# One full-precision q, k, v product in the local layers, small rotary tables, an end in halves and a new order, in an eight-core attention kernel

## The chip, the cores and the metric

The kernel runs on the 8 cores of one Trainium2 chip. Each core works on two of the sixteen sequences, and the cores exchange nothing. The time of a run is that of the slowest core, in microseconds (us). The engines are TensorE (PE, with PEld for its weight loads), VectorE (DVE), ScalarE (ACT), GpSimd (POOL) and SyncE (SP), which issues the DMAs.

## The reference, cut to what matters

The input x has the shape (16, 512, 128). One causal attention layer (16 query heads over 4 key groups, head size 8, rotary position code), between layernorms and with a residual, is followed by two local layers, again between layernorms and with a residual:

```python
x = x + layernorm(causal_attention(layernorm(x)))      # rotary: xe*cos - xo*sin, xe*sin + xo*cos
x = x + layernorm(two_local_layers(layernorm(x)))

def local_layer(x, ...):                               # DIM 128, 8 heads of 64, window 64
    h = shift_token(x)
    q, k, v = split(h @ wqkv, 3)                       # (512, 128) @ (128, 1536)
    q, k = l2norm(q) * qs, l2norm(k) * ks
    q, k = rotary_xpos(q, k)
    x = x + local_attention(q * 8, k, v) @ wo          # each window sees itself and the one before
    h = layernorm(shift_token(x)) * lg + lb
    a, g = split(h @ w1 + b1, 2)                       # 128 -> 2 * 341
    return x + (a * gelu(g)) @ w2 + b2
```

## The kernel before

Everything is kept in on-chip memory from the first load to the last store. Each of a core's two sequences (b = 0 and 1) is four tiles of 128 tokens. The work is cut into some 1100 small tasks, named `name:arg:layer:sequence`, with the PSUM bank that a task fills behind it. All of them stand in one written table, `ORDER`; every engine walks this table and runs the tasks that are its own (`walk`), so the table alone sets each engine's order. Between engines a task waits on semaphores whose counts are worked out from the table (`to_fill`, `to_read`, `until_read`). A task whose name ends in `_v` is one that ACT or POOL could do and that the table gives to DVE. PSUM has two double banks (pa, pb) and four single ones (s0 to s3).

The program goes through these stages, the two sequences half a stage apart. In the causal layer, scores are made once to find each row's maximum (`causal_scores` L1201 and L1204 on PE, `causal_row_max` L913 on DVE) and once more, transposed, for the exponential (`causal_scores_t` L1223, `causal_exp` L721). At its start `causal_rope_sin` (L882, DVE) and `causal_rope_cos` (L619, POOL) turn q and k by tables that hold each angle once for each of the 20 heads.

In a local layer, `project_qk` and `project_v` (`product3`, L1281 to L1283) form q, k and v of a tile. Weights and stream are each cut into a rounded part (float32r: `split_high` L737, `h` L752) and the rest (`split_low` L937, `low` L973), and three products of rounded operands are added in PSUM. ACT then squares q and k (L763), DVE sums the squares (`square_sums` L977) and turns q and k (`rope` L995 to L997). POOL or DVE adds the crossed part (`rope_add` L529, `rope_add_v`), `newton` (L346 to L348) makes the inverse norms after all four tiles, POOL or DVE multiplies by them (`scale` L540, `scale_v`), PE transposes (L1304). Then come scores (L1329), row maximum (L1009), exponential (L788), `weigh` (L545), transposes (L1339), copies to SBUF (L1014, L1024, L1028, L1032 on DVE, L695, L756, L767, L771 on ACT), values (L1351), the output product (L1360), and the gated layer: `gate` and `hidden` (L1378), `product` (L1096), `down` (L1393, in the last layer L1400 and L1402).

At the end, `down` of the last layer gathers all four tiles in one single bank. DVE takes their statistics (`last_variance` L838 to L844), ACT a first guess of the inverse root (L684, L686), DVE one Newton step (`last_rstd`), then for each half of the tiles `last_finish` (L1127, L1133) and SP the store.

## Time and profile before

| what | us |
|---|---|
| median of 3 runs (320.23 to 320.74) | 320.56 |
| the profiled execution, whole | 321.25 |
| its span on the slowest core (core 2) | 319.5 |
| spans of the eight cores | 311.9 to 319.5 |
| busy: PE | 277.3 (87%) |
| busy: DVE | 268.9 (84%) |
| busy: ACT | 188.5 (59%) |
| busy: POOL | 138.3 (43%) |

The span is the time from the first to the last instruction of the profiled core. An engine's busy time is the time in which at least one of its instructions was under way; on PE the instructions are pipelined and overlap, so that the sum over a line's instructions is more than the time they take. The mean granted clock of TensorE is 0.957 of full speed on this core.

### The profile page before, as it was taken

The numbers are of one execution on the slowest core, as the hardware profiler recorded it, in microseconds if no ns is written. First come the engines' busy times: TensorE is split into PE (matmuls) and PEld (weight loads), VectorE is DVE, ScalarE is ACT, GpSimd is POOL, SyncE is SP. The second block draws the span as 40 slices with busy tenths as digits, with TensorE's granted clock in tenths as the row PEclk, the third lists the DMA queues.
The fourth block names the chain that finished last, engine by engine and source line by source line (L and its number), as shares of the span: only waits on it lengthen the run. The fifth ranks groups of instructions, "written<-read, shape, count | busy, mean of one in ns | idle before, by whom it ended". The sixth has DMA issues, their size and how long they took to land.

```text
span 319.5 us, 6680 instructions; the slowest of 8 cores (311.9 to 319.5 us)
## 1 busy us (share of the span) xinstructions
PE 277.3 (87%) x2438; PEld 189.5 (59%) x2438; DVE 268.9 (84%) x559; ACT 188.5 (59%) x519; POOL 138.3 (43%) x262
## 2 busy tenths in 40 slices
PE   2549999999999995898998999998787789999980
PEld 1537766676655662865756766455565567675750
DVE  4698999779688999989999886789999999475746
ACT  2131776537567983359768895362576579865430
POOL 6130063354347496902977341006798862130000
PEclk9966999999999999599999999999799999999995
DMA  4595000000000000003122000000040500000002
GB/s 95 168 250 225 2 1 3 2 0 0 2 3 0 1 2 0 0 3 64 54 50 67 2 3 2 0 2 1 0 115 2 117 1 4 2 3 1 0 2 66
DMA packets 4832, 10.51 MB, mean 33 GB/s; under 512 B 448, under 2 KB 3264, under 8 KB 4544
## 3 DMA queue, kind: packets, MB, share of 16 engines
q1 hardware_dynamic: 4800, 10.08, 11.9%
q8 instruction: 20, 0.33, 0.4%
q14 instruction: 12, 0.10, 0.1%
HBM read 5.88 MB, written 0.52 MB: 20 GB/s over the span
## 4 chain that ended last, share of the span: by engine, by line
PE 55%; DVE 25%; issue 5%; ACT 4%; POOL 3%; DVEq 0%; ACTq 0%
PE psum L1201 8%; PE psum L1223 6%; PE psum L1378 6%; PE psum L1236 5%; PE psum L1153 5%; PE psum L1351 4%; DVE local_own L995 4%; PE psum L1360 4%; PE psum L1339 4%; DVE ss L977 3%; PE psum L1204 2%; ACT local_own L788 2%; DVE local_own L540 2%; DVE crossed_qk L996 2%; PE psum L1329 2%
## 5 line engine op out<-in xcount | busy, mean ns | idle before, releaser
L721 ACT ACTIVATE causal_own<-psum 128x512 f32<-128x512 f32 x80 | 43.7, 602 | 21.5 <-PE psum L1223 21.0
L913 DVE TENSOR_REDUCE causal_own<-psum 128x2 f32<-128x768 f32 (+3 forms) x44 | 48.1, 1123 | 6.4 <-PE psum L1204 6.0
L788 ACT ACTIVATE local_own<-psum,neg_max 128x128 f32<-128x128 f32 x128 | 45.4, 386 | 8.9 <-DVE neg_max L1009 8.8
L529 POOL TENSOR_TENSOR local_own<-local_own,crossed_qk 128x512 f32<-128x512 f32 x28 | 36.4, 1316 | 27.3 <-DVE crossed_qk L997 27.3
L545 POOL TENSOR_TENSOR local_own<-local_own,rden 128x512 f32<-128x512 f32 x20 | 23.5, 1187 | 42.8 <-DVE rden L1062 42.8
L611 POOL TENSOR_TENSOR idle<-idle 128x1 f32<-128x1 f32 x80 | 16.8, 211 | 54.2 <-ACT causal_own L721 54.1
L540 POOL TENSOR_TENSOR local_own<-local_own,rs 128x512 f32<-128x512 f32 x25 | 29.2, 1189 | 7.6 <-DVE rs L348 6.6
L1201 PE MATMUL psum<-causal_kT,causal_qT 128*128 128x256 f32 (+3 forms) x128 | 31.7, 356 | 0.0
L1153 PE MATMUL psum<-ident,causal_own 128*128 128x128 f32 x120 | 21.0, 311 | 11.7 <-DVE causal_own L906 5.8
L1223 PE MATMUL psum<-causal_qmT,causal_kT 128*128 128x384 f32 (+3 forms) x128 | 31.1, 348 | 0.0
L633 POOL TENSOR_SCALAR_AFFINE_SELECT causal_own<-causal_own 128x256 f32<-128x256 f32 (+1 forms) x80 | 28.9, 362 | 0.0
L788 ACT ACTIVATION_READ_ACCUMULATOR local_own<-psum,neg_max 128x1 f32 x128 | 28.8, 225 | 0.0
L1281 PE MATMUL psum<-w_high,h_high 128*128 128x512 f32 x48 | 22.3, 465 | 5.9 <-DVE crossed_qk L997 2.3
L1223 PEld LDWEIGHTS psum<-causal_qmT,causal_kT 128*128 128x128 f32 x128 | 19.9, 189 | 10.3 <-issue 6.6
L763 ACT ACTIVATE sq<-psum 128x1024 f32<-128x1024 f32 x16 | 16.4, 1026 | 14.3 <-PE psum L1283 13.9
L1153 PEld LDWEIGHTS psum<-ident,causal_own 128*128 128x128 f32 x120 | 15.6, 160 | 15.5 <-DVE causal_own L906 6.3
L1009 DVE TENSOR_REDUCE neg_max<-psum 128x8 f32<-128x1024 f32 x16 | 19.5, 1217 | 5.1 <-PE psum L1329 5.0
L1304 PE MATMUL psum<-ident,local_own 128*128 128x128 f32 x128 | 19.4, 296 | 4.7 <-POOL local_own L540 2.6
L1236 PE MATMUL psum<-causal_own 128*32 128x384 f32 (+3 forms) x256 | 23.2, 443 | 0.0
L1378 PE MATMUL psum<-local_own,w_centred 128*128 128x512 f32 (+1 forms) x48 | 23.1, 597 | 0.1
L695 ACT COPY local_own<-psum 128x512 f32<-128x512 f32 x28 | 16.1, 601 | 10.7 <-PE psum L1339 6.3
L1201 PEld LDWEIGHTS psum<-causal_kT,causal_qT 128*128 128x128 f32 x128 | 18.8, 197 | 5.0 <-issue 3.5
(154 smaller groups left out, 612.2 us busy)
## 6 DMA issues: line engine op xcount, KB each, us to landing
local_own<-local_own SPq DMA_DIRECT2D x4, 512.0 KB, 4.4
ffn<-local_ffn SPq DMA_DIRECT2D x2, 793.5 KB, 14.0
w_raw<-local_w SPq DMA_DIRECT2D x2, 768.0 KB, 12.6
local_own<-local_own SPq DMA_DIRECT2D x4, 384.0 KB, 5.6
tabs<-tab SPq DMA_DIRECT2D x2, 512.0 KB, 13.1
x<-x SPq DMA_DIRECT2D x2, 256.0 KB, 5.4
out<-local_own SPq DMA_DIRECT2D x4, 128.0 KB, 1.9
cos<-cos SPq DMA_DIRECT2D x1, 320.0 KB, 7.8
```

Of the source, the lines that this page charges most:

```text
L529: eng.tensor_tensor(qk[b][:, i, which], qk[b][:, i, which], crossed_of(i, l, b)[:, which], ALU.add).then_inc(roped[on_vector("rope_add", n ...
L540: eng.tensor_tensor(a, a, factor, ALU.mult).then_inc(scaled[on_vector("scale", n, l, b)], 1)
L545: eng.tensor_tensor(probs[b][:, h % 4], probs[b][:, h % 4], rden[b][:, h, :].rearrange("p (i a) -> p i a", a=1).to_broadcast([P, TT, P]), ...
L633: pool.affine_select(out=a, in_=a, compare_op=ALU.is_ge, fill=0.0, base=0, pattern=[[0, len(columns)], [1, P]], channel_multiplier=-1).the ...
L721: act.activation(probs_c[b][:, f % SLOTS], bank, ACT.Exp, scale=SCALE1).then_inc(read, 1)
L788: last = act.activation(probs[b][:, h % 4, i, :], bank[:, a, i * P:(i + 1) * P], ACT.Exp, bias=neg_max[b][:, h, i:i + 1], accum_out=sums[b ...
L913: dve.tensor_reduce(qpack[b][:, i, js[0]:js[-1] + 1, two, NEG_MAX].rearrange("p j g -> p g j"), bank[:, :, 0:len(js) * w].rearrange("p g ( ...
L1153: last = pe.transpose(bank[:, t * P:(t + 1) * P], src(t), ident[:])
L1201: pe.matmul(bank[:, a, n * w:(n + 1) * w], qT_c[b][:, j, i * P:(i + 1) * P], kT_c[b][:, 2 * a + gp, 0:w], start=(n == 0), stop=False, skip ...
L1223: last = pe.matmul(bank[:, col:col + T - s * P], kT_c[b][:, g, s * P:(s + 1) * P], qmT[b][:, j % 2, s * P:T], start=True, stop=True)
L1236: last = pe.matmul(bank_of[which][ROWS * g:ROWS * (g + 1), s * P:T], v_c[b][:, s, g, :], probs_c[b][:, slot, col:col + T - s * P], start=( ...
L1378: pe.matmul(bank[0:r, :], w1c[:, l, half, c * P:c * P + r], h2[b], start=True, stop=True).then_inc(full, 1)
```

## The change

- **The product.** Every q, k or v tile of the local layers is one float32 product of the unrounded stream and weights (`product_of`, L1269 in the kernel after) in place of three products of rounded parts. `split_high`, `split_low`, `h` and `low` go: 2 copies of 1536 columns and 8 of 256 on ACT, as many subtractions on DVE. The product waits for the stream itself.
- **The tables.** `cos` and `sin` of the causal layer hold 8 numbers per token instead of 160, and are read repeatedly for each head. The two loads shrink from 320 KB each to 16 KB each.
- **The end.** In the last layer the four tiles of `down` lie in a double bank, two in each half. The last of the three chunks is a task of its own for each half (`last_down`), and `last_variance`, `last_seed` and `last_rstd` run for each half. `last_finish` is as before.
- **The order.** The table is written anew from its first line to its last. By its names, DVE gets 4 more `rope_add` (8 instead of 4), 2 more `scale` (9 instead of 7), 1 `weigh` fewer and 3 copies fewer, while POOL gets 4 `rope_add` and 2 `scale` fewer and 1 `weigh` more.

```diff
@@ -76,169 +76,169 @@
 PAIR_BANKS, SINGLE_BANKS = ("pa", "pb"), ("s0", "s1", "s2", "s3")
 
 OWN_STEPS = {"causal_variance": 3, "causal_rstd": 3, "causal_divide": 1, "newton": 3,
-             "variance": 2, "rstd": 3, "last_variance": 3, "last_rstd": 3}
+             "variance": 2, "rstd": 3, "last_variance": 3, "last_rstd": 3, "last_finish": 1}
 
 
 ORDER = """
-causal_x_turn:0:0:0:s0 causal_center:0:0:0:s1 causal_x_turn:0:0:1:s2 causal_variance:0:0:0 causal_seed:0:0:0 causal_copy_w:0:0:0
+causal_x_turn:0:0:0:s0 causal_variance:0:0:0 causal_seed:0:0:0 causal_copy_x:0:0:0 causal_center:0:0:0:s1 causal_copy_w:0:0:0
...
@@ -355,7 +355,7 @@
-    lay = lambda a: np.tile(a, (1, QK1 // DH1)).reshape(TT, P, QK1).transpose(1, 0, 2).astype(np.float32)
+    lay = lambda a: a.reshape(TT, P, DH1).transpose(1, 0, 2).astype(np.float32)
...
-        cos, sin = sb("cos", [P, TT, QK1]), sb("sin", [P, TT, QK1])
+        cos, sin = sb("cos", [P, TT, DH1]), sb("sin", [P, TT, DH1])
-        w_high = sb("w_high", [D, DEPTH, 3 * INNER], F32R)
-        with nc.sbuf_tensor("w_raw", [D, DEPTH, 3 * INNER], F32) as w_raw:
-            pass
-        w_low = sb("w_low", [D, DEPTH, 3 * INNER], F32R)
+        w = sb("w", [D, DEPTH, 3 * INNER])
+        def last_tile(which, t):
+            return bank_of[which][:, t // 2, t % 2 * P:(t % 2 + 1) * P]
@@ -615,8 +616,10 @@
-                cols = PARTS[part]
-                pool.tensor_tensor(turned[b][:, :, cols], qkv[b][:, :, cols], cos[:, :, cols], ALU.mult).then_inc(rope_step[b][part], 1)
+                heads_of = lambda a: a[b][:, :, PARTS[part]].rearrange("p i (n d) -> p i n d", d=DH1)
+                of = heads_of(qkv)
+                pool.tensor_tensor(heads_of(turned), of, cos[:].rearrange("p i (a d) -> p i a d", a=1).to_broadcast([P, TT, of.shape[2], DH1]),
+                                   ALU.mult).then_inc(rope_step[b][part], 1)
@@ -732,24 +735,9 @@
-            def split_high(l, b, arg):
-                act.wait_ge(w_loaded[l], 16)
-                act.copy(w_high[:, l], w_raw[:, l]).then_inc(high_split[l], 1)
-            def h(l, b, half):
-                act.wait_ge(edges_made, B)
-                if half == 0:
-                    act.wait_ge(half_made[b], l + 1)
-                elif l == 0:
-                    until_read(act, "causal_u_turn", 0, 0, b)
-                else:
-                    until_read(act, "down", 0, l - 1, b)
-                act.copy(h_high[b][:, some(half)], u[:, b, some(half)]).then_inc(h_made[b][half], 1)
...
@@ -877,9 +867,11 @@
-                pick = lambda a, e: a[:, :, PARTS[part]].rearrange("p i (n e) -> p i n e", e=2)[:, :, :, e]
+                pick = lambda a, e: a[:, :, PARTS[part]].rearrange("p i (n c e) -> p i n c e", c=DH1 // 2, e=2)[:, :, :, :, e]
+                wave = lambda e, n: sin[:].rearrange("p i (a c e) -> p i a c e", a=1, e=2)[:, :, :, :, e].to_broadcast([P, TT, n, DH1 // 2])
-                    dve.tensor_tensor(pick(crossed[b], e), pick(qkv[b], 1 - e), pick(sin[:], e), ALU.mult).then_inc(rope_step[b][part], 1)
+                    of = pick(qkv[b], 1 - e)
+                    dve.tensor_tensor(pick(crossed[b], e), of, wave(e, of.shape[2]), ALU.mult).then_inc(rope_step[b][part], 1)
@@ -932,10 +924,6 @@
-            def split_low(l, b, arg):
-                dve.wait_ge(high_split[l], 1)
-                dve.tensor_tensor(w_low[:, l], w_raw[:, l], w_high[:, l].bitcast(F32), ALU.subtract).then_inc(low_split[l], 1)
@@ -966,11 +954,6 @@
-            def low(l, b, half):
-                dve.wait_ge(h_made[b][half], l + 1)
-                tokens = some(half)
-                dve.tensor_tensor(h_low[b][:, tokens], u[:, b, tokens], h_high[b][:, tokens].bitcast(F32), ALU.subtract).then_inc(h_low_made[b][half], 1)
@@ -1109,33 +1092,38 @@
-            def last_variance(l, b, arg):
-                step = steps(dve, "last_variance", 0, l, b)
-                bank, _ = to_read(dve, "down", 0, DEPTH - 1, b)
-                statistics(step, stats[b], mv[b], var4[b][:], lambda t: bank[:, t * P:(t + 1) * P])
-            def last_rstd(l, b, arg):
-                step = steps(dve, "last_rstd", 0, l, b)
-                dve.wait_ge(last_seeded[b], 1)
-                rsqrt_from(dve, step, rstd4[b][:], seed4[b][:], var4[b][:], tmp4[b][:])
+            def last_variance(l, b, half):
+                step = steps(dve, "last_variance", half, l, b)
+                if half:
+                    to_read(dve, "down", 0, DEPTH - 1, b)
+                else:
+                    dve.wait_ge(first_down[b], 1)
+                which, _ = flow.at("down", 0, DEPTH - 1, b)
+                two = slice(2 * half, 2 * half + 2)
+                statistics(step, stats[b][:, two], mv[b][:, two], var4[b][:, two], lambda t: last_tile(which, 2 * half + t))
+            def last_rstd(l, b, half):
+                step = steps(dve, "last_rstd", half, l, b)
+                dve.wait_ge(last_seeded[b], half + 1)
+                two = slice(2 * half, 2 * half + 2)
+                rsqrt_from(dve, step, rstd4[b][:, two], seed4[b][:, two], var4[b][:, two], tmp4[b][:, two])
             def last_finish(l, b, half):
-                bank, read = to_read(dve, "down", 0, DEPTH - 1, b)
+                step = steps(dve, "last_finish", half, l, b)
+                which, _ = flow.at("down", 0, DEPTH - 1, b)
-                    last = dve.tensor_scalar(y[b][:, t, :], bank[:, t * P:(t + 1) * P], mv[b][:, t, 0:1], rstd4[b][:, t:t + 1],
+                    last = dve.tensor_scalar(y[b][:, t, :], last_tile(which, t), mv[b][:, t, 0:1], rstd4[b][:, t:t + 1],
-                done, count = (first_normal[b], 1) if half == 0 else (read, flow.at("down", 0, DEPTH - 1, b)[1] + 1)
-                last.then_inc(done, 1)
-                dve.wait_ge(done, count)
-                dve.tensor_tensor(y[b][:, two], y[b][:, two], x1[:, b, two], ALU.add).then_inc(added[b], 1)
+                step(last)
+                last = dve.tensor_tensor(y[b][:, two], y[b][:, two], x1[:, b, two], ALU.add)
+                last.then_inc(added[b], 1)
...
@@ -1276,28 +1264,33 @@
-            def product3(bank, full, l, b, i, o):
+            def product_of(bank, full, l, b, i, o):
-                pe.matmul(bank, h_high[b][:, t], w_high[:, l, cols], start=True, stop=False)
-                pe.matmul(bank, h_high[b][:, t], w_low[:, l, cols], start=False, stop=False)
-                last = pe.matmul(bank, h_low[b][:, t], w_high[:, l, cols], start=False, stop=True)
+                product = pe.matmul(bank, u[:, b, t], w[:, l, cols], start=True, stop=True)
-                    last.then_inc(full, 1)
+                    product.then_inc(full, 1)
             def prepared(l, b, i):
-                pe.wait_ge(h_low_made[b][i // (TT // 2)], l + 1)
-                pe.wait_ge(low_split[l], 1)
+                half = i // (TT // 2)
+                pe.wait_ge(edges_made, B)
+                pe.wait_ge(w_loaded[l], 16)
+                if half == 0:
+                    pe.wait_ge(half_made[b], l + 1)
+                elif l == 0:
+                    until_read(pe, "causal_u_turn", 0, 0, b)
+                else:
+                    until_read(pe, "down", 0, l - 1, b)
             def project_v(l, b, i):
-                product3(bank, full, l, b, i, 2)
+                product_of(bank, full, l, b, i, 2)
             def project_qk(l, b, i):
-                product3(bank[:, 0], None, l, b, i, 0)
-                product3(bank[:, 1], full, l, b, i, 1)
+                product_of(bank[:, 0], None, l, b, i, 0)
+                product_of(bank[:, 1], full, l, b, i, 1)
@@ -1391,17 +1384,29 @@
+                    if c == HC - 1:
+                        last.then_inc(filled[which], 1)
                 else:
-                    tiles = [(slice(t * P, (t + 1) * P), bank_of[which][:, t * P:(t + 1) * P]) for t in range(TT)]
-                        for t, (tokens, to) in enumerate(tiles):
-                            pe.matmul(to, carried[b][:, tokens], ident[:], start=(t == 0), stop=False, skip_group_check=True)
-                    for tokens, to in tiles:
-                        last = pe.matmul(to, hid[b][r, c, tokens], w2(l, c)[r], start=False, stop=(c == HC - 1), skip_group_check=True)
-                if c == HC - 1:
-                    last.then_inc(filled[which], 1)
+                        for t in range(TT):
+                            pe.matmul(last_tile(which, t), carried[b][:, t * P:(t + 1) * P], ident[:], start=(t % 2 == 0), stop=False,
+                                      skip_group_check=True)
+                    for t in range(TT):
+                        pe.matmul(last_tile(which, t), hid[b][r, c, t * P:(t + 1) * P], w2(l, c)[r], start=False, stop=False,
+                                  skip_group_check=True)
+            def last_down(l, b, half):
+                c = HC - 1
+                until_read(pe, "hidden", c, l, b)
+                which, _ = flow.at("down", 0, l, b)
+                r = slice(0, chunk(c))
+                for t in range(2 * half, 2 * half + 2):
+                    last = pe.matmul(last_tile(which, t), hid[b][r, c, t * P:(t + 1) * P], w2(l, c)[r], start=False, stop=True,
+                                     skip_group_check=True)
+                last.then_inc(filled[which] if half else first_down[b], 1)
```


Three places of the new order, on DVE. The first is the rotation of sequence 0 at the start (L882 is L874 in the kernel after; `128x4x16` is k, `128x4x64` is q). Before:

```order
L872 SCALAR_TENSOR_TENSOR causal_own<-psum,rstd_0,causal_bias_sb 128x192 x2
L882 TENSOR_TENSOR causal_own<-causal_own,sin 128x4x16 x2
L882 TENSOR_TENSOR causal_own<-causal_own,sin 128x4x64 x2
L888 TENSOR_TENSOR causal_own<-causal_own 128x4x32
L903 CAST causal_own<-causal_own 128x16x8
L905 COPY causal_own<-causal_own 128x16x8
L906 TENSOR_TENSOR causal_own<-causal_own 128x16x8
L888 TENSOR_TENSOR causal_own<-causal_own 128x4x128
L903 CAST causal_own<-causal_own 128x64x8
L905 COPY causal_own<-causal_own 128x64x8
L906 TENSOR_TENSOR causal_own<-causal_own 128x64x8
```

After:

```order
L862 SCALAR_TENSOR_TENSOR causal_own<-psum,rstd_0,causal_bias_sb 128x192 x2
L874 TENSOR_TENSOR causal_own<-causal_own,sin 128x4x64 x2
L880 TENSOR_TENSOR causal_own<-causal_own 128x4x128
L895 CAST causal_own<-causal_own 128x64x8
L897 COPY causal_own<-causal_own 128x64x8
L898 TENSOR_TENSOR causal_own<-causal_own 128x64x8
L874 TENSOR_TENSOR causal_own<-causal_own,sin 128x4x16 x2
L880 TENSOR_TENSOR causal_own<-causal_own 128x4x32
L895 CAST causal_own<-causal_own 128x16x8
L897 COPY causal_own<-causal_own 128x16x8
L898 TENSOR_TENSOR causal_own<-causal_own 128x16x8
```

q is now turned and packed ahead of k.

The second is the end of the norms of sequence 1 in layer 0 (`newton` is the three rows with `seeds`; the row `local_own<-local_own,crossed_qk` is `rope_add_v`, `local_own<-local_own,rs` is `scale_v`). Before:

```order
L1001 TENSOR_SCALAR ss<-ss 128x64
L1032 COPY local_own<-psum 128x512
L346 TENSOR_TENSOR tmp<-seeds 128x64
L347 SCALAR_TENSOR_TENSOR tmp<-tmp,ss 128x64
L348 SCALAR_TENSOR_TENSOR rs<-tmp,seeds 128x64
L1009 TENSOR_REDUCE neg_max<-psum 128x8
L540 TENSOR_TENSOR local_own<-local_own,rs 128x512
L995 TENSOR_TENSOR local_own<-psum,tabs 128x1024
L996 TENSOR_TENSOR crossed_qk<-psum,tabs 128x16x32
```

After:

```order
L984 TENSOR_SCALAR ss<-ss 128x64
L530 TENSOR_TENSOR local_own<-local_own,crossed_qk 128x512
L346 TENSOR_TENSOR tmp<-seeds 128x64
L347 SCALAR_TENSOR_TENSOR tmp<-tmp,ss 128x64
L348 SCALAR_TENSOR_TENSOR rs<-tmp,seeds 128x64
L541 TENSOR_TENSOR local_own<-local_own,rs 128x512
L992 TENSOR_REDUCE neg_max<-psum 128x8
L978 TENSOR_TENSOR local_own<-psum,tabs 128x1024
L979 TENSOR_TENSOR crossed_qk<-psum,tabs 128x16x32
L980 TENSOR_TENSOR crossed_qk<-psum,tabs 128x16x32
```

One `rope_add_v` stands now ahead of `newton`, and `scale_v` ahead of the row maximum.

The third is the end of the program (`mv` and `var_1` are statistics, `rstd_0` and `rstd_1` the inverse roots of the two sequences). Before:

```order
L844 TENSOR_SCALAR var_1<-mv 128x4
L1127 TENSOR_SCALAR local_own<-psum,mv,rstd_0 128x128 x2
L1133 TENSOR_TENSOR local_own<-local_own,x 128x256
L1127 TENSOR_SCALAR local_own<-psum,mv,rstd_0 128x128 x2
L1133 TENSOR_TENSOR local_own<-local_own,x 128x256
L346 TENSOR_TENSOR tmp_1<-seed_1 128x4
L347 SCALAR_TENSOR_TENSOR tmp_1<-tmp_1,var_1 128x4
L348 SCALAR_TENSOR_TENSOR rstd_1<-tmp_1,seed_1 128x4
L1127 TENSOR_SCALAR local_own<-psum,mv,rstd_1 128x128 x2
L1133 TENSOR_TENSOR local_own<-local_own,x 128x256
L1127 TENSOR_SCALAR local_own<-psum,mv,rstd_1 128x128 x2
L1133 TENSOR_TENSOR local_own<-local_own,x 128x256
```

After:

```order
L346 TENSOR_TENSOR tmp_1<-seed_1 128x2
L347 SCALAR_TENSOR_TENSOR tmp_1<-tmp_1,var_1 128x2
L348 SCALAR_TENSOR_TENSOR rstd_1<-tmp_1,seed_1 128x2
L1117 TENSOR_SCALAR local_own<-psum,mv,rstd_0 128x128 x2
L1120 TENSOR_TENSOR local_own<-local_own,x 128x256
L346 TENSOR_TENSOR tmp_1<-seed_1 128x2
L347 SCALAR_TENSOR_TENSOR tmp_1<-tmp_1,var_1 128x2
L348 SCALAR_TENSOR_TENSOR rstd_1<-tmp_1,seed_1 128x2
L1117 TENSOR_SCALAR local_own<-psum,mv,rstd_1 128x128 x2
L1120 TENSOR_TENSOR local_own<-local_own,x 128x256
L1117 TENSOR_SCALAR local_own<-psum,mv,rstd_0 128x128 x2
L1120 TENSOR_TENSOR local_own<-local_own,x 128x256
```

All four pieces of `last_finish` stand last in both. The Newton step of sequence 1 is there twice now, once for each half, and the second half of its statistics stands just ahead.

## Rows read from the trace of the kernel before

**Rows 1.** Busy time by stretch: start:end, length, PE, PEld, DVE, ACT, POOL, clock, DMA

```profile
60.00:106.00 46.00, 45.89 (x361) 28.48 (x354) 37.79 (x85) 28.05 (x58) 20.78 (x83) 1.00 0.01 1
109.00:165.00 56.00, 48.91 (x417) 35.09 (x415) 53.85 (x106) 35.78 (x92) 35.69 (x55) 0.94 0.08 18
189.00:213.00 24.00, 23.79 (x174) 13.61 (x172) 17.39 (x47) 13.76 (x30) 2.36 (x2) 1.00 0.00 1
213.00:267.00 54.00, 44.67 (x399) 31.33 (x398) 52.77 (x73) 32.89 (x101) 38.21 (x32) 0.97 0.15 35
228.00:245.00 17.00, 14.41 (x69) 10.81 (x68) 16.34 (x21) 10.39 (x17) 16.84 (x15) 0.92 0.24 55
```

**Rows 2.** Timeline, PE's products in layer 1: start, length, engine, line, operation

```profile
218.58 0.40 PE L1281 MATMUL psum<-w_high,h_high 128*128 128x512 f32 x1
218.81 0.40 PE L1282 MATMUL psum<-w_low,h_high 128*128 128x512 f32 x1
...
229.21 0.63 PE L1282 MATMUL psum<-w_low,h_high 128*128 128x512 f32 x1
229.64 0.63 PE L1283 MATMUL psum<-w_high,h_low 128*128 128x512 f32 x1
```

**Rows 3.** Chain that ended last, one piece in the gated layer: start, length

```profile
293.43 1.72 PE psum L1378 x4
```

**Rows 4.** Groups by line and shape, DVE: busy time, mean ns, idle before

```profile
L995 DVE TENSOR_TENSOR local_own<-psum,tabs 128x1024 f32<-128x1024 f32 x16 | 19.4, 1213 | 0.0
L1014 DVE COPY local_own<-psum 128x512 f32<-128x512 f32 x20 | 13.3, 676 | 2.5 <-PE psum L1351 1.3 <-PE psum L1339 1.1
L545 DVE TENSOR_TENSOR local_own<-local_own,rden 128x512 f32<-128x512 f32 x12 | 9.8, 836 | 0.2
L973 DVE TENSOR_TENSOR h_low<-u,h_high 128x256 fp32r<-128x256 f32 x8 | 3.4, 420 | 1.6 <-ACT h_high L752 1.5
L937 DVE TENSOR_TENSOR w_low<-w_raw,w_high 128x1536 fp32r<-128x1536 f32 x2 | 3.5, 1748 | 0.0
```

**Rows 5.** One line's instructions, both engines: duration min/median/max in ns

```profile
L529 POOL TENSOR_TENSOR local_own<-local_own,crossed_qk x28: 1262/1280/1719, 113.4 to 255.7; 128x512 f32<-128x512 f32 x28
L529 DVE TENSOR_TENSOR local_own<-local_own,crossed_qk x4: 678/1309/1665, 116.5 to 170.2; 128x512 f32<-128x512 f32 x4
...
L540 DVE TENSOR_TENSOR local_own<-local_own,rs x7: 712/1525/1557, 128.8 to 251.0; 128x512 f32<-128x512 f32 x7
```

**Rows 6.** Timeline, DVE before the rotation of sequence 0

```profile
12.32 0.74 DVE L872 SCALAR_TENSOR_TENSOR causal_own<-psum,rstd,causal_bias_sb 128x192 f32<-128x192 f32 x2 [0.94 <-DMA causal_bias_sb<-causal_b]
14.66 2.37 DVE L882 TENSOR_TENSOR causal_own<-causal_own,sin 128x64 f32<-128x64 f32 x4 [0.35 <-DMA sin<-sin]
```

**Rows 7.** DMA issues: count, KB each, median us to landing

```profile
sin<-sin SPq DMA_DIRECT2D x1, 320.0 KB, 11.2
```

**Rows 8.** Timeline, the rounding of half a stream ahead of its product

```profile
209.26 0.40 ACT L752 CAST h_high<-u 128x256 fp32r<-128x256 f32 x1 [3.88 <-DVE u L1102]
209.70 0.43 DVE L973 TENSOR_TENSOR h_low<-u,h_high 128x256 fp32r<-128x256 f32 x1 [0.53 <-ACT h_high L752]
210.18 0.50 PE L1281 MATMUL psum<-w_high,h_high 128*128 128x512 f32 x1
```

**Rows 9.** Timeline, DVE at the end

```profile
308.52 0.75 DVE L1096 SCALAR_TENSOR_TENSOR local_own<-psum,bias,local_own 85x512 f32<-85x512 f32 x1 [1.89 <-PE psum L1378]
310.62 0.89 DVE L838 BATCH_NORM_STATS2 stats<-psum 128x6 f32<-128x128 f32 x4
312.17 0.73 DVE L1127 TENSOR_SCALAR local_own<-psum,mv,rstd 128x128 f32<-128x128 f32 x2
314.37 0.15 DVE L346 TENSOR_TENSOR tmp<-seed 128x4 f32<-128x4 f32 x1
314.96 0.73 DVE L1127 TENSOR_SCALAR local_own<-psum,mv,rstd 128x128 f32<-128x128 f32 x2
316.82 0.42 DVE L1133 TENSOR_TENSOR local_own<-local_own,x 128x256 f32<-128x256 f32 x1
```

346 lines of the change are left out of this document (174 added, 172 removed).

## The prediction

> **What bounds the kernel now.** I read the busy time by stretch first, because the shares of the whole span (PE 87%, DVE 84%) hide that the bound changes hands. In the causal stretch PE is busy for 45.89 of 46.00 us and DVE for 37.79. From 109 to 165 us, layer 0's projections and norms, DVE is busy for 53.85 of 56.00 and PE for 48.91. From 189 to 213, the gated layers of layer 0, PE has 23.79 of 24.00 and DVE 17.39. From 213 to 267, layer 1's projections and norms, DVE has 52.77 of 54.00 [rows 1]. POOL is second there: 16.84 of 17.00 us between 228 and 245. So an instruction taken off DVE can count only in the second and fourth of these, one put on PE only in the first and third.
>
> Then I read the timeline of the product itself, the ends of DVE's idle times at the start, the hand-over from one layer to the next, and the tail.
>
> **The product.** A product of rounded parts has 0.40 us in its row, but the next starts 0.23 us later (218.58, 218.81) [rows 2]; durations overlap, and the pace is what PE pays. Three take 0.69 us. For float32 the trace has the gated layer, whose matmul of 128x512 stands as two records: four records, two matmuls, take 1.72 us [rows 3], 0.86 each. The change puts one such in place of three, 48 times (2 layers, 2 sequences, 4 tiles, 3 parts): PE gets 48 x (0.86 - 0.69) = 8.2 us **more** work, not less. At the lower of the clock's two levels, 1.2 GHz in place of 2.4, the three go at 0.43 us each (229.21, 229.64) [rows 2], 1.29 together; 0.43 against 0.23 is a factor of 1.87, so the one would be at most about 1.7.
>
> Most of the 48 fall where DVE is the bound and PE has 7 and 9 us to spare (56.00 less 48.91, 54.00 less 44.67) [rows 1]. There the double banks let PE be a tile ahead of `rope`, and DVE passes 3072 columns for each tile (2048 in `rope`, 1024 in the sums), some 3.6 us at 1.21 for 1024 [rows 4], while the q and k product grows from 1.38 to 1.72. I count those at nothing. Those near the end of the 189 to 213 stretch meet a full PE: 8 products of sequence 0, 1.4 us.
>
> **What goes from DVE and ACT.** `low` is 8 x 0.42 = 3.4 us and `split_low` 2 x 1.75 = 3.5 us of DVE [rows 4]. Both `split_low` run where PE is the bound (at 71.9 and 196.0 us), so I count them at nothing. With `h` and `low` goes a hand-over: at the start of layer 1 ACT takes up the half stream at 209.26, DVE subtracts from 209.70, and PE starts at 210.18 [rows 8]. Without them PE could start at about 209.3, 0.9 us sooner, and give back 0.34 on the first q and k tile.
>
> **What the new order puts on DVE.** 4 more `rope_add` and 2 more `scale`. Their price on DVE ranges from 0.68 to 1.67 us and from 0.71 to 1.56, with medians of 1.31 and 1.53, while POOL's own are 1.28 for the add [rows 5]. At the medians they are 4 x 1.31 + 2 x 1.53 = 8.3 us, at the lowest 4.1. Against them stand 1 `weigh` (0.84) and 3 copies (0.68 each) fewer [rows 4]: 2.9 us. Net, at medians, DVE gets 5.4 us; with `low` gone, 2.0 more than before in the stretches where it is the bound, at the lowest prices 2.2 less. POOL in turn loses 6 operations of some 1.2 us, 7 us, two of the adds and one scale in layer 1, where it is full. Where it is POOL that PE's transposes wait for, this comes back.
>
> The medians of rows 5 are twice the lowest. The Trainium skill (SBUF, "SBUF: two separate sides") says why: DVE and GpSimd share one port pair under an exclusive lock, and a DVE operation with two SBUF inputs and a GpSimd operation fully block each other. The trace agrees with it only in part: DVE doubles, while the median of POOL's add, 1.28, is near its least, 1.26 [rows 5]. By the lock alone, an add moved from POOL to DVE would free the shared port by 0.6 us each time; by the rows it costs DVE 0.6 us extra and hardly helps POOL. The sum does not use it.
>
> **Stretch by stretch.**
> - Start: the two tables shrink from 320 KB to 16 KB each. The sine table lands 11.2 us after issue [rows 7], and DVE waits for it 0.35 us at 14.66, after waiting 0.94 us for the bias at 12.32 [rows 6], a load issued ahead of the tables but under way together with them. Bytes gone are 608 KB of the first 1.4 MB. Lower end: no more than the last wait goes, 0.35, and the repeated reads of small tables make the rotation dearer; its four instructions take 2.37 us [rows 6], and a half more on both sequences is +2.4: net +2.0. Upper end: bias and second input sequence come early enough that both waits and a part of the wait for sequence 1 go, -3.0. I take **-1.5**, nearest to the two waits (1.3).
> - Causal stretch: PE is full, and nothing of PE's work there changes but its order. **0**, from -1.8 (one `split_low`) to +1.5.
> - Layer 0, 109 to 189: 2 adds, 1 scale, 1 weigh more and 3 copies fewer on DVE, that is 2.6 + 1.5 + 0.8 - 2.0 = +2.9, less 4 `low` (1.7): +1.2 at medians, -0.8 at the lowest prices; relief of POOL by about 3.6. **0**, from -1.7 to +2.5.
> - The gated layers, 189 to 213: -0.9 for the hand-over, +1.4 for the products, and about -1 because with `split_low` and the two roundings out of the way DVE and ACT answer PE sooner (DVE waits here, so this is my choice, not a row). **-0.5**, from -1.5 to +1.5.
> - Layer 1, 213 to 267: 2 adds and 1 scale more (2.6 + 1.5), 2 weighs fewer (1.7), 1 copy more (0.7), 4 `low` gone (1.7): +1.4 at medians, -0.4 at the lowest. Three operations, some 3.6 us, leave POOL, which is full from 228 to 245. **-1.0**, from -3.0 to +2.5.
> - Tail: before, the last `product` ends at 309.27, DVE takes up the statistics at 310.62 and has them 1.55 us later, two pieces of `last_finish` take 2.2, the Newton step 0.6 (314.37 to 314.96) and two more pieces 2.3; the last ends at 317.24, 8.0 us after the product [rows 9]. In halves: the first half of the bank is full about 0.5 us sooner (product + 0.8); two half statistics of about 0.9 (half of the 0.89 of the four, and the fixed part in full), two Newton steps of 0.55, four pieces of 1.1: 0.8 + 1.8 + 1.1 + 4.4 = 8.1, and about 0.1 for a seed. **+0.25**, from 0 to +0.6. The sooner start is eaten by the fixed parts that are paid twice, and all four pieces still stand behind.
>
> Sum: -1.5 + 0 + 0 - 0.5 - 1.0 + 0.25 = **-2.75 us**, made against the profiled execution of 321.25 us (span 319.5): 318.5. The median of the runs is 0.7 below that execution, so 317.8.
>
> **Rivals.**
> 1. *PE becomes what DVE waits for (slower).* The 8.2 us of extra product time are not hidden: the stretch 109 to 165 opens with PE working through causal scores of sequence 1 and q and k tiles at once, and layer 1's tiles of sequence 0 are made inside the full stretch to 213. For it: PE is at 87% of the first of these. Against it: over both DVE-bound stretches PE has 16 us to spare. It decides once more than about 3 us of the 8.2 are exposed. With half exposed on top of what I count (1.4 is in the sum), +2.7, and with the moved operations at medians, +2.6 for both layers, the time is 317.8 + 5.3 = 323.1.
> 2. *The moved work eats everything (no change).* DVE's moved operations cost their medians and POOL's relief is worth nothing: +2.6 on the forecast, 320.4.
> 3. *All of it counts.* The start gives 3.0, layer 0 -1.7, the gated layers -1.5 and layer 1 -3.0, with the tail at +0.25: -8.9 would be the end of the range; half of the way beyond my sum is -5.8, 314.7.
> 4. *The change does not do what it says:* only the end could fail to, since halves do not finish sooner by the working above. It is in the sum at +0.25.
>
> **How the numbers follow.** Forecast 0.45 (316.3 to 319.4, its own range), rival 3 0.17, rival 2 0.15, rival 1 0.23. This kernel's measurement can tell about 0.2%, 0.6 us, from no change. Faster by that: all of the forecast but the 0.03 nearest to 320, rival 3, and 0.03 of rival 2: 0.62. The same: 0.13, most of it rival 2. Slower: 0.25, rival 1 and the rest. The range leaves out one in ten at either side: 312.9 to 322.8.
>
> **What would show it.** In the profile after: products of `psum<-w,u` as 96 records at a pace of 0.43 us, PE's busy time higher by about 8 us less the overlap that goes; no row of L752, L973, L737, L937; DVE's rotation of sequence 0 starting at about 13 us in place of 14.66; DVE still over 95% busy in both projection stretches, with 8 rows of `rope_add` and 9 of `scale` on it at 0.7 to 1.6 us; POOL lower by some 7 us; the last piece of `last_finish` some 8.2 us after the last `product`. The prediction is wrong if DVE shows long waits for the product in those stretches (rival 1), if DVE's busy time there rises while the stretches do not shorten (rival 2), or if the rotation's instructions get so much dearer that the start is later than before.

## The result: slower by 0.45%, and what the profile after shows

The changed kernel takes 322.0 us (median of 20 runs) beside 320.5 for the kernel before on the same chip. The ratio is 1.0045, with an interval of 1.003 to 1.006: **slower by 1.4 us**, where 317.8 was forecast. The profiled execution took 321.64 us, its span is 319.9. Ratios compare undisturbed executions only: in the others (here one of 20, with 352.2 us) the cores of a die show a lower clock and a longer time.

The page of the profile after: busy time by engine, then groups (busy us, mean ns | idle before and what ended it):

```profile
PE 282.8 (88%) x2390; PEld 177.9 (56%) x2390; DVE 265.7 (83%) x563; ACT 184.9 (58%) x516; POOL 128.9 (40%) x257
...
L1269 PE MATMUL psum<-w,u 128*128 128x512 f32 x96 | 46.6, 604 | 2.2 <-ACT local_own L744 0.6
L751 ACT ACTIVATE sq<-psum 128x1024 f32<-128x1024 f32 x16 | 16.5, 1029 | 16.8 <-PE psum L1269 16.8
```

DVE's rotation sums and scales, from the view by line and shape, same columns:

```profile
L530 DVE TENSOR_TENSOR local_own<-local_own,crossed_qk 128x512 f32<-128x512 f32 x8 | 9.4, 1197 | 0.0
L541 DVE TENSOR_TENSOR local_own<-local_own,rs 128x512 f32<-128x512 f32 x9 | 8.6, 962 | 0.3
```

The edits did what they say: 96 records of the product, 8 sums and 9 scales on DVE, PE 5.5 us busier than before (277.3), DVE 3.2 less (268.9), POOL 9.4 less (138.3). The stretches that answer to [rows 1], with the same columns:

```profile
60.00:106.00 46.00, 45.43 (x354) 29.05 (x347) 35.42 (x76) 27.17 (x55) 20.62 (x85) 1.00 0.00 1
109.00:165.00 56.00, 51.46 (x409) 29.56 (x402) 52.13 (x104) 36.37 (x92) 31.76 (x54) 0.97 0.08 18
189.00:213.00 24.00, 23.43 (x165) 12.44 (x164) 13.97 (x44) 12.53 (x27) 2.21 (x3) 1.00 0.00 1
213.00:267.00 54.00, 47.80 (x352) 27.34 (x351) 52.18 (x70) 33.49 (x102) 37.36 (x33) 0.97 0.15 36
```

DVE has lost 1.7 us of work from 109 to 165, and the time is not there: from the first rotation to the first row maximum the table below has 32.5 us where before has 31.8. To find where time went I took seven marks on DVE's timeline, which each kernel has, and the lengths between them, in us. The first five marks are starts of operations, the last two are ends. This table has the slowest core of one profiled execution of each kernel:

| kernel | first causal maximum at | to first rotation, layer 0 | to Newton, sequence 0 | to first row maximum | to first rotation, layer 1 | to last `product` | to last addition |
|---|---|---|---|---|---|---|---|
| before | 26.56 | 82.40 | 18.13 | 13.66 | 73.39 | 95.13 | 7.97 |
| after | 24.95 | 83.34 | 15.80 | 16.66 | 72.91 | 95.34 | 8.61 |
| product alone (e1) | 26.67 | 81.91 | 16.06 | 14.23 | 73.32 | 94.72 | 7.98 |
| halves alone (e3) | 25.66 | 82.20 | 18.17 | 13.67 | 73.37 | 95.41 | 8.79 |
| all three, old order (e5) | 25.99 | 82.16 | 16.06 | 14.24 | 73.34 | 95.07 | 8.78 |
| after, Newton freed (e9) | 25.80 | 83.34 | 15.80 | 15.94 | 72.91 | 95.32 | 8.59 |
| before, limit freed (e10) | 25.61 | 82.29 | 15.67 | 16.35 | 73.40 | 95.04 | 7.96 |
| after, old middle (e13) | 23.70 | 83.35 | 15.80 | 14.57 | 74.33 | 95.38 | 8.59 |
| product, tables, early finish (e8) | 25.83 | 82.16 | 16.07 | 14.23 | 73.29 | 94.72 | 7.14 |

One core can mislead. In one and the same execution of before the first mark lies between 22.8 and 26.6 us, the next length between 80.9 and 82.6, and the length to Newton is 18.1 on six cores and 15.7 on cores 4 and 5. So here are the means over the eight cores of these executions:

| kernel, mean of 8 cores | first causal maximum at | to first rotation, layer 0 | to Newton, sequence 0 | to first row maximum | to first rotation, layer 1 | to last `product` | to last addition | sum |
|---|---|---|---|---|---|---|---|---|
| before | 24.88 | 81.56 | 17.52 | 13.68 | 73.39 | 95.07 | 7.98 | 314.1 |
| after | 23.25 | 83.34 | 15.80 | 17.25 | 72.95 | 94.20 | 8.61 | 315.4 |
| product alone (e1) | 25.11 | 81.77 | 16.06 | 14.23 | 73.31 | 94.72 | 7.98 | 313.2 |
| all three, old order (e5) | 24.08 | 82.01 | 16.06 | 14.23 | 73.32 | 95.08 | 8.78 | 313.6 |
| after, old middle (e13) | 23.20 | 83.33 | 15.80 | 14.56 | 74.35 | 94.86 | 8.60 | 314.7 |
| e15 (below) | 23.34 | 83.33 | 15.80 | 14.56 | 74.36 | 95.28 | 7.68 | 314.4 |
| e15, old start (e18) | 23.14 | 82.19 | 15.81 | 14.56 | 74.33 | 94.87 | 7.68 | 312.6 |
| product, tables, early finish (e8) | 24.15 | 81.47 | 16.06 | 14.23 | 73.31 | 94.73 | 7.13 | 311.1 |

After against before, by these means: the start is 1.6 us sooner, and all of it is lost before the first rotation (106.4 us before, 106.6 after); 1.7 are won before Newton and 3.6 lost behind it; 0.4 and 0.9 are won in the next two lengths; the end is 0.6 longer. Together that is +1.3, close to the 1.4 measured.

On the slowest core of after the last length but one is 95.34 us, where the clock of PE is lower and DVE waits for PE twice, 0.48 and 0.53 us, which it does not on core 2. On cores 0 and 3 the clock granted from 252 to 262 us is 0.83 and the length 95.3; on the six others it is 1.00 and the length is 93.7 to 93.9. Core 3 and, in the second row, core 2, with the columns of [rows 1]:

```profile
252.00:262.00 10.00, 7.92 (x96) 6.21 (x96) 8.87 (x14) 6.31 (x36) 5.25 (x6) 0.83 0.03 9
252.00:262.00 10.00, 9.46 (x162) 7.41 (x166) 9.87 (x17) 8.03 (x44) 4.86 (x5) 1.00 0.01 2
```

PE had waited 2.53 us for a `scale` on both of these cores before it, so the wait alone does not tell where the clock falls. In the same way cores 1, 4 and 7 have 0.86 between 130 and 142 us where the others have 0.92 to 1.00, and a length to the first row maximum of 18.2 in place of 16.7.

My theories were A (the longer product costs), B (the new order costs), C (the halves cost).

### The profile page after: what moved, and what is told of

Its sections match the earlier page's. It is cut to its first block, busy times and chain, and to the rows that moved or that the text cites. A ratio compares the mean times of both kernels' runs of the same rounds, so it can differ in the third digit from the quotient of the medians.

```text
span 319.9 us, 6605 instructions; the slowest of 8 cores (315.7 to 319.9 us)
## 1 busy us (share of the span) xinstructions
PE 282.8 (88%) x2390; PEld 177.9 (56%) x2390; DVE 265.7 (83%) x563; ACT 184.9 (58%) x516; POOL 128.9 (40%) x257
## 4 chain that ended last, share of the span: by engine, by line
PE 48%; DVE 38%; issue 5%; ACT 2%; DVEq 0%; ACTq 0%
DVE causal_own L905 6%; DVE local_own L978 5%; PE psum L1344 5%; PE psum L1269 5%; PE psum L1353 4%; PE psum L1371 4%; PE psum L1332 4%; PE psum L1322 4%; DVE ss L960 4%; PE psum L1189 4%; PE psum L1141 3%; PE psum L1211 3%; DVE local_own L530 3%; DVE crossed_qk L979 2%; DVE crossed_qk L980 2%
## 5 line engine op out<-in xcount | busy, mean ns | idle before, releaser
L1269 PE MATMUL psum<-w,u 128*128 128x512 f32 x96 | 46.6, 604 | 2.2 <-ACT local_own L744 0.6
L546 POOL TENSOR_TENSOR local_own<-local_own,rden 128x512 f32<-128x512 f32 x21 | 22.5, 1088 | 49.6 <-DVE rden L1045 49.6
L530 POOL TENSOR_TENSOR local_own<-local_own,crossed_qk 128x512 f32<-128x512 f32 x24 | 31.0, 1308 | 27.7 <-DVE crossed_qk L980 27.7
L612 POOL TENSOR_TENSOR idle<-idle 128x1 f32<-128x1 f32 x80 | 16.0, 200 | 56.4 <-ACT causal_own L724 56.2
L1211 PE MATMUL psum<-causal_qmT,causal_kT 128*128 128x512 f32 (+3 forms) x128 | 32.7, 357 | 0.7 <-DVE causal_own L997 0.7
L1189 PE MATMUL psum<-causal_kT,causal_qT 128*128 128x256 f32 (+3 forms) x128 | 29.7, 341 | 2.2 <-ACT causal_kT L712 1.0
L776 ACT ACTIVATION_READ_ACCUMULATOR local_own<-psum,neg_max 128x1 f32 x128 | 29.6, 231 | 0.0
L541 POOL TENSOR_TENSOR local_own<-local_own,rs 128x512 f32<-128x512 f32 x23 | 26.5, 1178 | 5.9 <-DVE rs L348 5.2
L1269 PEld LDWEIGHTS psum<-w,u 128*128 128x128 f32 x96 | 16.6, 189 | 19.7 <-issue 18.9
L1297 PEld LDWEIGHTS psum<-ident,local_own 128*128 128x128 f32 x128 | 15.3, 148 | 13.7 <-DVE local_own L541 7.4
```

Of the source, the lines that this page charges most:

```text
L530: eng.tensor_tensor(qk[b][:, i, which], qk[b][:, i, which], crossed_of(i, l, b)[:, which], ALU.add).then_inc(roped[on_vector("rope_add", n ...
L541: eng.tensor_tensor(a, a, factor, ALU.mult).then_inc(scaled[on_vector("scale", n, l, b)], 1)
L776: last = act.activation(probs[b][:, h % 4, i, :], bank[:, a, i * P:(i + 1) * P], ACT.Exp, bias=neg_max[b][:, h, i:i + 1], accum_out=sums[b ...
L1189: pe.matmul(bank[:, a, n * w:(n + 1) * w], qT_c[b][:, j, i * P:(i + 1) * P], kT_c[b][:, 2 * a + gp, 0:w], start=(n == 0), stop=False, skip ...
L1211: last = pe.matmul(bank[:, col:col + T - s * P], kT_c[b][:, g, s * P:(s + 1) * P], qmT[b][:, j % 2, s * P:T], start=True, stop=True)
L1269: product = pe.matmul(bank, u[:, b, t], w[:, l, cols], start=True, stop=True)
```

## Experiments: one part at a time in the old order

Each line of a diff like `- h:*` stands for all such steps of the order. The "mean span" of the expectations is the mean over all cores of the compared runs.

**e1, the product alone.**
```diff
- split_high, split_low, h:*, low:*          (steps of the order)
- three products of w_high, w_low, h_high, h_low
+ pe.matmul(bank, u[:, b, t], w[:, l, cols], start=True, stop=True)
```


> The kernel before, in its old order, with one float32 product in place of three of rounded parts: the splits of w and u and the copies they needed (split_high, split_low, h, low) are gone, everything else stands where it stood. Theory A (TensorE's longer product is what ate the gain: the matrix engine gets 48 x 0.17 = 8.2 us more, and the tiles for the first squares and rotations come later): slower, +1.5 to +4 us over 320.5, so 322 to 324.5, ratio 1.005 or more, and the row of the squares of layer 0 and 1 waits longer for the product line. Theory B (the new order, with rotation sums and scales moved onto VectorE, ate it, and the product itself is paid back by what it removes on VectorE): same or faster, 319 to 320.7, ratio 0.995 to 1.001.


Measured: ratio 0.9954 (0.992 to 0.9985), **faster by 1.5 us**. Theory A falls as the cause of the loss, and most of PE's 8.2 us more are hidden. One piece is not. In before, DVE waits for nothing between 109 us and Newton. In e1 it waits for a transpose of PE that stands behind a q and k product:

```profile
120.06 0.26 DVE L901 RECIPROCAL rden_c<-psum 128x16 f32<-128x16 f32 x1 [0.90 <-PE psum L1124]
```

**e2, the small tables alone.**
```diff
- cos, sin = sb("cos", [P, TT, QK1]), sb("sin", [P, TT, QK1])
+ cos, sin = sb("cos", [P, TT, DH1]), sb("sin", [P, TT, DH1])
```


> The kernel before with the small rotary tables alone (cos and sin of 8 columns, broadcast in the instruction), old order. My own step said that the start would end 1.5 us earlier by them and by a new order of the start. If the tables alone are what brings the start forward: the bias wait and the first rotation begin 0.9 to 1.5 us earlier, and the time is 319.0 to 320.0 (0.995 to 0.999). If the start is hidden behind later waits (theory B's corollary: what VectorE gains early it gives back at the next wait): 320.3 to 320.8, same within 0.1%. If the broadcast operand costs VectorE time: the two sine products take over 0.96 us each and the time is above 321.


Measured: 0.9994 (0.996 to 1.003), the same within 1 us.

**e3, the end in halves alone.**
```diff
- down:2:1:b  last_variance:0:0:b  last_seed:0:0:b  last_rstd:0:0:b
+ last_down:0:1:b last_down:1:1:b  last_variance, last_seed, last_rstd :0 and :1
```


> The kernel before with the end in halves alone (last_down, and statistics, seed and rstd for two tiles each, on a pair of banks), otherwise old order. Predicted in the record: the end from the last product to the last addition 8.0 -> 8.2 us. The after kernel showed 8.6. Theory C (halves pay the fixed part of small instructions twice and win no overlap): +0.3 to +0.8 us, 320.8 to 321.3. If the halves overlap with the last product: 319.8 to 320.3.


Measured: 1.0033 (1.0003 to 1.006), slower by 1.1 us, a little more than expected, of which the table shows 0.8 in the last column and 0.3 just before. Theory C holds.

**e4, the new order alone.**


> The new order, with none of the three changed computations: three products of rounded parts (splits and low parts put in right where their consumers need them), large tables, end whole. Theory B (the order with its moved work on VectorE is what loses): slower than before by as much as the after kernel or more, 321.5 to 324. Theory A (the product loses, the order gains 2 us and more): faster, 317.5 to 319.5. Note that the removed work (7 us of VectorE for splits and low parts, of which I counted 3.4 on the path) is back in it, in places that nobody tuned, so a result 1 to 2 us above 320.5 fits both; then the pair with the new order and the product only tells them apart.


Measured: 1.0345 (1.029 to 1.04). As said beforehand, its split steps stand where nobody fitted them in, so this run decides nothing; e5 takes its place.

**e5, all three in the old order; e7, product and tables in the old order.**


> All three changed computations (product, small tables, end in halves) in the old order of the work. Mean span over the cores of the undisturbed runs so far: before 316.7, product alone 315.2, tables alone 316.4, halves alone 318.2, after 318.1. If the three add up (-1.5, -0.3, +1.4): 316.4, a time of about 320.2 (ratio 0.998 to 1.000), and the new order is then what costs the rest, some 1.7 us (theory B). If the new order is innocent and the three spoil one another (theory A': the product's gain is lost once the start is earlier): 318, time about 322, ratio 1.004 to 1.006.

> Product and small tables in the old order, end whole. If product and tables add up: mean span 314.9, time 318.5 to 319.2, ratio 0.993 to 0.997, faster than both kernels. If both win the same wait (the start's gain is taken by the first float32 products): 315.2, ratio 0.995 to 0.997, no better than the product alone. If theory A holds after all: slower than the product alone, 316 or more.


Measured: e5 0.9996 (0.997 to 1.002), e7 0.9963 (0.993 to 0.9994). e5 makes what after makes, from the old order, and is 1.6 us faster than after. So **the new order costs 1.6 us (B)**, with an error of about 0.9 by the two intervals; product and halves cancel within the noise, and the tables add nothing that shows.

**e6, the new order with a whole end.**


> The kernel after with the end whole again: the last down product in one bank, statistics, seeds and rstd for four tiles at once, otherwise the new order. Theory C (the halves cost 1.1 to 1.4 us at the end wherever they stand): mean span 318.1 -> 316.7 to 317.0, time 320.5 to 320.9, as before; the stretch from the last product on VectorE to the last addition 8.6 -> 8.0 us. If the new order makes use of the halves (statistics of the first sequence lie in idle time): 317.8 to 318.3 and no gain.


Measured: 1.0025 (1.0004 to 1.005); 0.6 us below after, half of what theory C gave, at the edge of what can be told. The last stretch is 7.99 us, against 8.61.

## Experiments: the port that VectorE and GpSimd share

In before, one of DVE's small operations, `limit` on 64 elements a partition, stands with 2.73 us; it is the second of these rows (timeline: start, length; the last row is GpSimd's two rotation sums):

```profile
120.86 1.21 DVE L977 TENSOR_REDUCE ss<-sq 128x16 f32<-128x1024 f32 x1
122.10 2.73 DVE L1001 TENSOR_SCALAR ss<-ss 128x64 f32<-128x64 f32 x1
124.76 1.21 DVE L995 TENSOR_TENSOR local_own<-psum,tabs 128x1024 f32<-128x1024 f32 x1
...
122.28 2.51 POOL L529 TENSOR_TENSOR local_own<-local_own,crossed_qk 128x512 f32<-128x512 f32 x2
```

It ends at 124.83, GpSimd's second sum at 124.79. It is the same on six of before's eight cores. On cores 4 and 5 `limit` slips through, although it again starts 0.18 us ahead of the two sums (rows of core 4):

```profile
120.34 0.26 DVE L1001 TENSOR_SCALAR ss<-ss 128x64 f32<-128x64 f32 x1
...
120.52 2.52 POOL L529 TENSOR_TENSOR local_own<-local_own,crossed_qk 128x512 f32<-128x512 f32 x2
```

There the length to Newton is 15.7 us in place of 18.1, and all that follows is as on the other cores (13.7, 73.4, 95.1 and 8.0), so the 2.4 us are kept to the end. In the profiled executions of before, e2 and e3, which share this stretch, 20 cores of 24 are caught. In e1 the sums start 0.5 us later, `limit` slips through in front of them, and a rotation that reads PSUM runs beside them at its full 1.21 us; the first Newton operation is caught at their end. All eight cores of e1 have it so:

```profile
122.00 0.39 DVE L972 TENSOR_SCALAR ss<-ss 128x64 f32<-128x64 f32 x1
122.31 1.21 DVE L966 TENSOR_TENSOR local_own<-psum,tabs 128x1024 f32<-128x1024 f32 x1
...
124.64 0.78 DVE L344 TENSOR_TENSOR tmp<-seeds 128x64 f32<-128x64 f32 x1
...
122.82 2.51 POOL L524 TENSOR_TENSOR local_own<-local_own,crossed_qk 128x512 f32<-128x512 f32 x2
```

In after, two sums of GpSimd stand beside the Newton operations instead, and the second and third of these end at 125.62 and 126.84, 0.1 us behind the ends of GpSimd's two (125.51 and 126.76, at 1.25 each):

```profile
124.09 0.21 DVE L346 TENSOR_TENSOR tmp<-seeds 128x64 f32<-128x64 f32 x1
124.34 1.28 DVE L347 SCALAR_TENSOR_TENSOR tmp<-tmp,ss 128x64 f32<-128x64 f32 x1
125.65 1.19 DVE L348 SCALAR_TENSOR_TENSOR rs<-tmp,seeds 128x64 f32<-128x64 f32 x1
...
124.26 2.50 POOL L530 TENSOR_TENSOR local_own<-local_own,crossed_qk 128x512 f32<-128x512 f32 x2 [0.18 <-DVE crossed_qk L980]
```

The Trainium skill (SBUF — State Buffer, "SBUF: two separate sides") says of the port pair of the two engines that whichever "starts first gets the pair for the whole instruction; the other fully blocks". The ends above agree with it to 0.1 us. Which one is first can't be read from the start times in the rows: in before `limit` starts 0.18 us ahead on every core, and waits on six of them.

This says what the product alone won. From the first rotation to the first row maximum e1 takes 30.3 us, a core of before that is caught 31.8, a free one 29.4. Against a free core e1 loses the 0.9 us for which DVE waits for PE and wins 0.4 in layer 1. So the gain of 1.5 us is mostly that before is caught on most of its cores; no run has the product against a before that is free on all of them.

**e9, after with Newton freed; e10, before with limit freed.** In both, two of GpSimd's sums move behind its first scale:
```diff
- rope_add:7:0:0 rope_add:6:0:0 ... scale:1:0:0          (e9)
+ scale:1:0:0 rope_add:7:0:0 rope_add:6:0:0
- rope_add:4:0:0 ... newton:0:0:0 ... rope_add:5:0:0 scale:1:0:0     (e10)
+ newton:0:0:0 ... scale:1:0:0 rope_add:4:0:0 rope_add:5:0:0
```


> The kernel after, with one edit of GpSimd's order: its two rotation sums 7 and 6 of sequence 0, layer 0, start behind its first scale instead of in front of it, so that they no longer run beside the three small Newton operations on VectorE (in the profile after: 0.21, 1.28 and 1.19 us for operations that take 0.21 to 0.23 elsewhere). Port theory (these two GpSimd operations hold VectorE's small ones back, and VectorE is what the stretch hangs on): the three take 0.7 to 1.3 us, the first row maximum of layer 0 comes 1 to 2 us earlier, time 320.0 to 321.0 instead of 321.8. Rival (the stretch hangs on TensorE or on a later wait that takes the gain): Newton short, the time within 0.3 us of after.

> The kernel before, with one edit of GpSimd's order: its rotation sums 4 and 5 of sequence 0, layer 0, start behind its first scale. In the profile before they ran beside the limit operation on VectorE (128 x 64 elements, 2.73 us; it takes 0.20 us elsewhere). Port theory: limit takes 0.2 to 0.4 us, the time falls by 1 to 2.3 us, to 318.3 to 319.5, and then most of what the product alone gained (1.4 us) was that its new timing slid limit out from under the two sums, not the removed low parts. If the product's own removals are the gain: limit is short but the time stays within 0.4 us, because VectorE then waits elsewhere.


Measured: e9 1.0034 (1.001 to 1.006), at most a little below after; e10 1.0004 (0.997 to 1.004), no gain. The small operations did become short, in e10 `limit` by 2.45 us. It came back behind Newton (table: 13.66 to 16.35): the operations that stand there now wait in place of `limit`. Rows of e10:

```profile
121.05 0.28 DVE L1001 TENSOR_SCALAR ss<-ss 128x64 f32<-128x64 f32 x1
...
125.96 1.75 DVE L529 TENSOR_TENSOR local_own<-local_own,crossed_qk 128x512 f32<-128x512 f32 x1
...
132.79 1.20 DVE L844 TENSOR_SCALAR var<-mv 128x4 f32<-128x4 f32 x1
...
139.92 1.23 DVE L1009 TENSOR_REDUCE neg_max<-psum 128x8 f32<-128x1024 f32 x1 [0.98 <-PE psum L1329]
...
125.45 3.39 POOL L529 TENSOR_TENSOR local_own<-local_own,crossed_qk 128x512 f32<-128x512 f32 x2
128.80 3.94 POOL L540 TENSOR_TENSOR local_own<-local_own,rs 128x512 f32<-128x512 f32 x3
```

GpSimd's two sums take 3.39 us instead of 2.51, and DVE's statistics of sequence 1 (`var`, 0.32 us in before) are caught beside the next sum. DVE then waits for PE. My port theory had the mechanism and not the price. Freed by a move of the sums, `limit` brings nothing, as the sums meet other operations; freed where the sums stay in their place, on cores 4 and 5 of before, it brings 2.4 us.

**e11, all rotation sums and scales on GpSimd; e12, e8 with the edit of e10.**


> The kernel after with every rotation sum and every scale of the local layers on GpSimd (8 and 9 instructions taken from VectorE), same places in the order. My rival that the moved work eats the gain says: VectorE loses 18 us of busy time, so where VectorE bounds (two projection stretches) the time falls, 1 to 3 us, to 319 to 321. The opposite (GpSimd then becomes what TensorE's transposes wait for): GpSimd's 17 more instructions of about 1.1 us stand behind one another, and the time rises by 2 us or more, to 324 or more.

> The fastest so far (product, small tables, old order, first last_finish early: mean span 313.5 where before has 315.9) with the same edit as in the kernel before: GpSimd's rotation sums 4 and 5 of sequence 0, layer 0, behind its first scale. In that kernel limit and the first Newton operation lose 0.2 and 0.6 us to them. Port theory: 0.3 to 0.8 us less, mean span 312.8 to 313.2, ratio 0.989 to 0.991. Rival: the fourth scale on VectorE then waits for sum 4, which is late, and the time rises by up to 1 us.


Measured: e11 1.047 (1.0435 to 1.050), slower by 15 us: GpSimd alone is far too slow for these 17 operations. Before had 11 of them on DVE already, so the run does not price the six that the change moved; no run does. e12 0.9975 (0.995 to 1.0005), 2 us slower than e8 (0.9914): the time rose as its rival said, by more, but no wait of DVE for sum 4 stands in the profile. It shows what e10 shows, `var` at 1.20 us, and a first row maximum 1.8 us later than in e8.

## Experiments: where the new order loses

**e13, the old middle in after.** From Newton to the first row maximum the engines' shares and PE's turns as in before.
```diff
- newton scale_v:3 ... scale_v:2 rope_add_v:5 scale_v:4 ... scale_v:5
-   rope_add:7 rope_add:6 scale:7 scale:1 scale:6 scale:0; project_v:0, project_v:3, then scores:0
+ rope_add:5 newton ... scale_v:2 rope_add_v:6 scale_v:0 scale_v:4
+   scale:1 scale:3 scale:5 scale:6 rope_add:7 scale:7; project_v:3, scores:0, then project_v:0
```


> The kernel after, with the stretch of the order from Newton to the first row maximum of layer 0, sequence 0, written as in the kernel before: GpSimd's rotation sum 5 ahead of Newton, then four scales, one sum, one scale on GpSimd and three scales and one sum on VectorE (after: three sums and scales of GpSimd moved to VectorE), the k and q turns in the old order, one v product ahead of the scores instead of two. If this stretch carries the loss of the new order: Newton to first maximum falls from 16.7 to 14.2 to 14.8 us, the time by 1.5 to 2.4, to 319.5 to 320.4, mean span 315.8 to 316.5 against a before of 315.8. If the loss is spread (the work before Newton, the last layer): the stretch shortens but a later wait takes it, time 321 or more.


Measured: 1.0023 (1.0003 to 1.004), 0.7 us below after, half of what was expected. The stretch shrinks from 16.66 to 14.57 us, as expected (17.25 to 14.56 in the mean), and 1.4 come back in the next, where DVE now waits for the squares of sequence 1's first product (this row is e13's; in after the wait is 0.95 us):

```profile
147.15 1.22 DVE L960 TENSOR_REDUCE ss<-sq 128x16 f32<-128x1024 f32 x1 [1.70 <-ACT sq L751]
```

So here, once DVE is not late, the product of the next sequence is. Another 0.7 us come back up to the last `product`, by the means.

**e14, the first finish early in after; e8 and e16, the same in the old order.** The steps of sequence 0's finish stand behind sequence 1's statistics; its first half moves into the idle time ahead of them.
```diff
- last_variance:0:0:1 ... last_finish:0:0:0      (e8, e16; e14: behind product:0:1:1)
+ last_finish:0:0:0 last_variance:0:0:1
```


> The kernel after with last_finish of the first half of sequence 0 moved ahead, behind VectorE's product 0 of sequence 1, where VectorE idles 0.96 us. If the halves lose because sequence 0's finish stands at the very end: the stretch from the last product to the last addition falls from 8.6 to 7.5 us and the time by 0.8 to 1.1, to about 321. If the seeds' path over ScalarE sets the end in halves: at most 0.3 us.

> As the run with product and tables in the old order, and in addition the first half's last_finish of sequence 0 (two subtractions with scale, one addition, about 1.1 us of VectorE) moved ahead of last_variance of sequence 1, into the idle 0.9 us in which VectorE waits for the last product. Expected: it shortens the stretch from the last product to the last addition from 8.0 to about 7.1 us, so the time by 0.6 to 0.9 against the run beside it, if the second finish (1.1 us) still covers the seed's 0.45 us on ScalarE. If the end hangs on the seed and not on VectorE's row of work: no gain (within 0.2 us).

> The old order with the product and the early first finish, but the large tables. If the small tables carry nothing: mean span within 0.3 us of the same kernel with them (2.4 below before, ratio 0.992). If they carry 0.4 to 0.8 us, as the start of e2 said: 1.7 to 2.0 below before.


Measured: e14 1.0013 (0.999 to 1.004), 1.0 us below after; e8 0.9914 (0.988 to 0.995); e16 0.9943 (0.992 to 0.997). The last stretch falls from 7.98 to 7.14 us (e8). e8 and e16 are **the fastest of all, 1.8 to 2.8 us below before**; with or without the small tables their mean spans lie 2.5 and 2.4 us below that of before. The end of e8 (its last `product` starts at 305.55):

```profile
305.55 0.75 DVE L1071 SCALAR_TENSOR_TENSOR local_own<-psum,bias,local_own 85x512 f32<-85x512 f32 x1 [1.89 <-PE psum L1358]
...
306.80 0.73 DVE L1102 TENSOR_SCALAR local_own<-psum,mv,rstd 128x128 f32<-128x128 f32 x2
307.56 0.43 DVE L1108 TENSOR_TENSOR local_own<-local_own,x 128x256 f32<-128x256 f32 x1
307.91 0.30 DVE L820 BATCH_NORM_STATS2 stats<-psum 128x6 f32<-128x128 f32 x1
```

and that of after, where DVE waits 0.45 us at 309.90, pays each set of statistics and each Newton step twice and still has four pieces of finish behind the statistics:

```profile
309.90 0.30 DVE L828 BATCH_NORM_STATS2 stats<-psum 128x6 f32<-128x128 f32 x1 [0.45 <-PE psum L1407]
...
310.93 0.29 DVE L828 BATCH_NORM_STATS2 stats<-psum 128x6 f32<-128x128 f32 x1
...
311.94 0.16 DVE L346 TENSOR_TENSOR tmp<-seed 128x2 f32<-128x2 f32 x1
...
312.53 0.73 DVE L1117 TENSOR_SCALAR local_own<-psum,mv,rstd 128x128 f32<-128x128 f32 x2
...
317.18 0.43 DVE L1120 TENSOR_TENSOR local_own<-local_own,x 128x256 f32<-128x256 f32 x1
```

**e15, three repairs at once; e17 and e18, the old start in after and in e15.** e17 takes the first 73 steps in the old order.


> The new order with product and small tables, the old middle of e13, the end whole, and sequence 0's first finish early. If the three repairs add up (1.5 to 2.4, 0.5, 0.9): mean span 318.0 - 3.3 = 314 to 315, time 317.5 to 318.8, level with the fastest in the old order (ratio 0.991 to 0.995). If the new order has a further loss: 319.5 or more.

> The kernel after, with the first 73 steps of its order (up to the row maximum 8 of sequence 0: statistics, products, rotations, packs, first turns and scores) as in the old order, the rest unchanged. Only the order differs. If the new start costs: TensorE's idle time between 20 and 124 us falls from 4.5 to 1.5 to 2.5 us, the stretch to Newton is 1.0 to 1.5 us shorter, and the time falls by 0.8 to 1.5, to 320.4 to 321.1 (ratio 1.000 to 1.002). If the earlier clock rise that the new start gives (the granted clock is at its higher level from 25 us on, in the old order from about 26.5) pays for the waits: within 0.3 us of after, ratio 1.0035 to 1.0055.

> The repaired new order of e15 (product, small tables, old middle, end whole, early first finish) with the old start. If the start is the missing part: mean span 0.8 to 1.5 us below e15's, that is 1.1 to 1.9 below before, ratio 0.992 to 0.995. If not: as e15, ratio 0.997.


Measured: e15 0.9972 (0.995 to 0.9994), 2.3 us below after, where the repairs were to give 3.3; e17 1.0038 (1.001 to 1.007) and e18 0.9972 (0.995 to 0.999), neither apart from its partner. The new start reaches its first maximum sooner, and then PE is idle more. PE's busy time (fourth number) from 24 to 40 us, after and, in the second fence, e5:

```profile
24.00:40.00 16.00, 13.77 (x95) 10.10 (x93) 15.19 (x22) 5.37 (x10) 0.03 (x1) 1.00 0.13 49
```

```profile
24.00:40.00 16.00, 15.99 (x106) 12.51 (x105) 14.36 (x24) 6.75 (x12) 0.00 (x0) 0.87 0.01 3
```

The clock of e5 is lower here, which makes its operations longer, but core 0 of e8, with the old start and a clock of 1.00, has 15.99 us too. On core 0 e17 has its first maximum 1.8 us later than after and the next stretch 1.3 us shorter: a start that is sooner is paid for by what comes behind. In the mean of the cores the first rotation comes at 106.6 us in after and 106.7 in e15, at 106.1 in e5 and 105.3 in e18.

Where after loses against e5, which does the same work, the means tell: 0.5 us up to the first rotation, and 2.8 from there to the first row maximum (3.0 lost behind Newton, 0.3 won ahead of it); 0.4, 0.9 and 0.2 are won again behind it. That is 1.8, beside 1.6 by the ratios. **Open:** no run wins this back. The old middle takes 2.7 us out and 2.1 return, the old start gives no difference in the time that stands clear of the noise, and no run tells apart what part of the 3.0 us is the moved work and what part the order of the transposes. e18, e15 with the old start, still ends behind e8, by 1.5 us in the means: 1.0 between the first row maximum and layer 1 (on the slowest cores 1.3 up to sequence 1's first rotation), and 0.5 at the end, where DVE waits 0.58 us ahead of 310.28 for ACT's first guess, a wait that in e8 a piece of finish covers. No run tried the stretch behind the first row maximum by itself.

## Why the prediction was wrong, step by step

The forecast was -2.75 us and the result +1.4. Term by term, with the means of eight cores behind each: start -1.5 (-1.6), causal stretch 0 (+1.8), layer 0 up to its first row maximum 0 (+1.9), the rest of layer 0 with its gated layers -0.5 (-0.4), layer 1 -1.0 (-0.9), tail +0.25 (+0.6). So two steps failed, both terms that were set at 0, and one term was mis-sized.

- **The causal term, 0** ("nothing of PE's work there changes but its order"): this step failed. The first causal maximum came 1.6 us sooner, as forecast: DVE's rotation began at 13.83 us in place of 14.66, and its two waits for DMAs fell from 1.29 to 0.23. But the next length is 1.8 longer in the mean, 0.9 on the slowest cores, as PE is busy for 13.77 of 16 us from 24 to 40 and not for all of it. With the old start the same length is 1.1 shorter (82.19 in e18, 83.33 in e15), so the new order of the start does it. Which part of the change brought the sooner start is open; the tables alone give nothing in the time that can be measured (e2; e8 against e16).
- **The layer 0 term, 0**: this step failed too. It set the moved work against POOL's relief as sums over the stretch. Ahead of Newton after wins 1.7 us, as on most of before's cores `limit` waits behind two sums of GpSimd and in after it does not. Behind Newton it loses 3.6: with the old middle (e13) 2.7 of these go, and with Newton freed (e9) 0.7 on the slowest core. Both are matters of which operations stand beside each other, and no count of added and removed work gives them.
- **The product** (+8.2 us on PE, hidden but for 1.4): right in its price (PE +5.5 busy, since overlapping records went) and in that most of it is hidden. The part that shows in e1 is not at the end of the gated layers, where I had it, but at the opening of layer 0's projections, 0.90 us, where I counted nothing and rival 1 had looked.
- **What goes from DVE**: e1 gains 1.5 us, as my terms for it did in sum (-0.5 and -1.0). That is partly luck: 0.4 lie in layer 1, and what e1 gains in layer 0 it gains only where before is caught at the port.
- **The new order on DVE**: the moved sums and scales cost 1.20 and 0.96 us in the mean, inside my bounds, and DVE's busy time fell in both projection stretches (53.85 to 52.13, 52.77 to 52.18). The terms of -0.5 and -1.0 came out at -0.4 and -0.9 in the mean of the cores. On the slowest cores the latter is +0.2, as the lower clock on after's slowest core costs 1.5. That the layer 1 term comes out does not show its reason, POOL's relief, which no run has by itself.
- **Tail, +0.25**: 0.64 in after and 0.82 in e3. The earlier start came as I had it: the statistics begin 0.90 us behind the end of the last `product` (309.00 to 309.90) instead of 1.35 (309.27 to 310.62 [rows 9]). Mis-sized were the doubled parts: two half statistics take 2.04 us (309.90 to 311.94) where I had 1.8, two Newton steps 0.59 each where I had 0.55, and the rest is the gaps between them.
- **Rivals**: rival 1 (the product exposed) is refuted by e1 as the cause. Rival 2 (the moved work eats everything) names the right part, the order, but its sign, a rising busy time of DVE, did not come. Both are also added up 1.0 too low: with the medians the layer 1 term goes from -1.0 to +1.4, so that the two layers are +3.6 on the forecast and not +2.6. Rival 2 is then 321.4 and rival 1 324.1; the outcome lies between. No case of mine had product and order with opposite signs.
- The rule of the port, which the prediction weighed and left out of the sum because the median of GpSimd's sum (1.28) is near its least [rows 5], holds in its ends: a small operation of DVE ends with GpSimd's. GpSimd pays too when it stands among DVE's large ones (1.70 us a sum in e10). In the sum it would have been needed as a matter of place, not of medians.

## What to carry to other kernels

Split a change that comes with a new order into its parts within the old order first: here one part (the product) was worth 1.5 us, one cost 1.1, and the order cost as much as the whole result. Compare lengths between marks on all cores before you explain them on one: here two cores of before ran 2.4 us ahead of the six others by one small operation. Price small SBUF-only VectorE operations next to GpSimd's large ones at the end of GpSimd's instruction, and before you move the large ones away, look at what they would meet next. At an end, look for finished work that stands behind a wait: moving one finish ahead of it gave 0.8 us in the last stretch, where cutting the work in halves cost 0.8.

## What the runs showed of the hardware

A VectorE operation on 64 elements a partition, 0.2 us by itself, took 2.73 us beside two GpSimd sums of 1.25 us each, two instructions of the other engine in a row, on six cores of before, and 0.26 on the two others, with the same 0.18 us between the starts, while rotations reading PSUM kept their 1.21 and 0.68 us beside the same sums. GpSimd waits too: with its sums moved among VectorE's scales they took 1.70 us each instead of 1.25 (e10). On two cores of after TensorE's granted clock is 0.83 from 252 to 262 us and 1.00 on the six others, and the stretch is 1.5 us longer on these two.
